# Summing gathered rows with one float32 product in place of three 16-bit products

### What is the reference?

```python
row, col = (edge_index[0], edge_index[1])            # src, dst
messages = jnp.einsum('ei,oi->eo', x[col], W) + b
out = jax.ops.segment_sum(messages * agg_weight, row, num_segments=x.shape[0])
...
x = _layernorm(x + out, axis=-1)
```

### Which lines change?

Rows and selections stay float32, and one float32 product per strip replaces the three products. `rest` and `xl`, their two subtractions and their semaphores go. The selection and the row of numbers that it is compared with become float32; the edge count reads the upper halves of the selection's words as bfloat16. The products now wait themselves for the gathered rows. Lists, strips and the other stages stay.

```diff
--- before.py
+++ after.py
@@ -16,7 +16,7 @@
 
 def gnn_resnorm_kernel(nc, x, src, dst, W, b, agg_weight, hi_scratch, place_scratch, out, most=128):
     f32, i32 = mybir.dt.float32, mybir.dt.int32
-    bf16, f16, f32r = mybir.dt.bfloat16, mybir.dt.float16, mybir.dt.float32r
+    bf16, f16 = mybir.dt.bfloat16, mybir.dt.float16
     ALU, ACT, AX = mybir.AluOpType, mybir.ActivationFunctionType, mybir.AxisListType.X
     P = 128
     N, D = x.shape
@@ -87,7 +87,7 @@
         ident_bf = sb("ident_bf", [P, P], bf16)
         not_earlier = sb("not_earlier", [P, 4, P], bf16)
         iota_nb = sb("iota_nb", [P, NB], f16)
-        iota_win = sb("iota_win", [P, 2 * GN], f16)
+        iota_win = sb("iota_win", [P, 2 * GN])
         iota_hi = sb("iota_hi", [P, HI, 2], bf16)
         part = sb("part", [P, 1])
         part_half = sb("part_half", [P, 1])
@@ -183,15 +183,10 @@
         xt = sb("xt", [P, R, 4, D])
         h = sb("h", [P, R, 4, D])
         y = sb("y", [P, R, 4, D])
-        sel = sb("sel", [P, 2, LISTS, SW], bf16)
-        rest = sb("rest", [P, 2, LISTS, D])
-        xl = sb("xl", [P, 2, LISTS, D], bf16)
-
-        def halves(tile, ring):
-            return tile[:].rearrange("p r k d -> p (r k d)").bitcast(bf16).rearrange(
-                "p (r k d two) -> p r k d two", r=ring, k=LISTS, two=2)
-
-        top, middle = halves(xg, RX), halves(rest, 2)
+        sel = sb("sel", [P, 2, LISTS, SW])
+
+        selh = sel[:].rearrange("p r k n -> p (r k n)").bitcast(bf16).rearrange(
+            "p (r k n two) -> p r k n two", r=2, k=LISTS, two=2)[:, :, :, :, 1]
         aggT = sb("aggT", [P, RO, GN])
         deg = sb("deg", [P, 2, GN], bf16)
         stats = sb("stats", [P, R, 4, 6])
@@ -276,8 +271,6 @@
         s_x = [sem(f"s_x{i}") for i in range(R)]
         s_st = [sem(f"s_st{i}") for i in range(R)]
         s_sel = sem("s_sel")
-        s_upper = sem("s_upper")
-        s_lower = sem("s_lower")
         s_agg = sem("s_agg")
         s_sum = sem("s_sum")
         s_aggc = sem("s_aggc")
@@ -676,22 +669,22 @@
                 def aggregate(g, u, n, period, m, mn):
                     last_group = g == GA - 1
                     q = u % 2
-                    pe.wait_ge(s_lower, min(g + 2, GA) if u % SPAN_G == SPAN_G - 1 else g + 1)
+                    if u % SPAN_G == 0:
+                        pe.wait_ge(s_first[m], 16 * mn + 16)
+                    pe.wait_ge(s_rest[m][u % SPAN_G], (16 * mn + 16) * len([k for k in CLASS[u % SPAN_G] if k]))
                     if u % SPAN_G < SPAN_G - 1:
                         pe.wait_ge(s_sel, LISTS * period + sum(len(c) for c in CLASS[:u % SPAN_G + 1]))
                     elif last_group:
                         pe.wait_ge(s_sel, LISTS * period + LISTS)
                     else:
+                        m1 = (m + 1) % RX
+                        pe.wait_ge(s_first[m1], 16 * mn + (32 if m1 == 0 else 16))
                         pe.wait_ge(s_sel, LISTS * period + LISTS + 1)
                     lists = lists_of(g)
                     at_least(pe, s_aggc, g - 1)
                     for i, (ring, half, k, cols, nodes) in enumerate(lists):
-                        nc.tensor.matmul(AGG[q][:, nodes], top[:, ring, k, :, 1], sel[:, half, k, cols],
-                                         start=(i == 0), stop=False, skip_group_check=True)
-                        nc.tensor.matmul(AGG[q][:, nodes], middle[:, half, k, :, 1], sel[:, half, k, cols],
-                                         start=False, stop=False, skip_group_check=True)
-                        last = nc.tensor.matmul(AGG[q][:, nodes], xl[:, half, k], sel[:, half, k, cols],
-                                                start=False, stop=(i == len(lists) - 1), skip_group_check=True)
+                        last = nc.tensor.matmul(AGG[q][:, nodes], xg[:, ring, k], sel[:, half, k, cols],
+                                                start=(i == 0), stop=(i == len(lists) - 1), skip_group_check=True)
                     last.then_inc(s_sum, 1)
                     if q == 1:
                         at_least(pe, s_degc, g // 2 - 1)
@@ -700,7 +693,7 @@
                             for row, group in ((0, even), (32, odd)):
                                 if i < len(group):
                                     ring, half, k, cols, nodes = group[i]
-                                    last = nc.tensor.matmul(DEG[g // 2 % 2][row:row + 32, nodes], ones_deg[:], sel[:, half, k, cols],
+                                    last = nc.tensor.matmul(DEG[g // 2 % 2][row:row + 32, nodes], ones_deg[:], selh[:, half, k, cols],
                                                             start=(i == 0), stop=(i == len(group) - 1), skip_group_check=True)
                         last.then_inc(s_agg, 2)
 
@@ -969,17 +962,9 @@
                 def select(g, u, n, period, m, mn):
                     dve.wait_ge(s_idx, period + 1)
                     at_least(dve, s_agg, g - (SPAN_G + 2))
-                    mine = CLASS[u % SPAN_G]
-                    lists = slice(mine[0], mine[-1] + 1)
-                    if u % SPAN_G == 0:
-                        dve.wait_ge(s_first[m], 16 * mn + 16)
-                    dve.wait_ge(s_rest[m][u % SPAN_G], (16 * mn + 16) * len([k for k in mine if k]))
-                    V.tensor_tensor(rest[:, m % 2, lists], xg[:, m, lists], top[:, m, lists, :, 1], ALU.subtract).then_inc(s_upper, 1)
-                    for k in mine:
+                    for k in CLASS[u % SPAN_G]:
                         V.tensor_scalar(sel[:, m % 2, k, 0:WIDTH[k]], iota_win[:, WIN[k]:WIN[k] + WIDTH[k]],
                                         now[:, m, k, 1:2], None, ALU.is_equal).then_inc(s_sel, 1)
-                    dve.wait_ge(s_upper, g + 1)
-                    V.tensor_tensor(xl[:, m % 2, lists], rest[:, m % 2, lists], middle[:, m % 2, lists, :, 1], ALU.subtract).then_inc(s_lower, 1)
 
                 def add_x(g, u, n, period, m, mn):
                     dve.wait_ge(s_out, g + 1)
```

### What did one profiled run look like?

One profiled execution on the slowest core, in us unless ns is written; L12 is line 12 of the kernel. 1 busy time (PEld: TensorE's weight loads), 2 busy tenths in 40 slices (PEclk: granted clock), 3 DMA queues, 4 the chain that ended last, 5 costly groups with the idle time before them and its releaser, 6 DMA issues.

```text
span 1289.3 us, 24246 instructions
## 1 busy us (share of the span) xinstructions
PE 889.5 (69%) x7748; PEld 625.9 (49%) x7773; DVE 859.2 (67%) x3868; ACT 655.0 (51%) x1683; POOL 603.3 (47%) x608
## 2 busy tenths in 40 slices
PE   5766766777664576777766786667776767676685
PEld 5533333333332354556655565545565555555564
DVE  7854554554562576667766777667776677766777
ACT  0343434434440355556555565555555556555568
POOL 2344344344437444554445544455444554445520
PEclk9988777777885687887888878788877888878879
DMA  1000000000022244455445544445544554444543
GB/s 52 18 26 18 18 26 18 18 26 18 17 66 67 79 141 152 154 157 154 142 152 152 159 152 145 149 152 157 152 144 152 152 166 146 148 146 152 164 138 136
DMA packets 81228, 141.20 MB, mean 110 GB/s; under 512 B 19552, under 2 KB 20588, under 8 KB 81100
## 3 DMA queue, kind: packets, MB, share of 16 engines
q1 hardware_dynamic: 62476, 110.55, 26.4%
q0 software_dynamic: 18624, 29.08, 9.0%
HBM read 87.64 MB, written 51.93 MB: 108 GB/s over the span
## 4 chain that ended last, share of the span: by engine, by line
PE 51%; issue 19%; DVE 11%; another core or an unknown queue 11%; ACT 6%; DMA 0%; ACTq 0%; POOL 0%; SPq 0%; DVEq 0%; POOLq 0%
PE bank L719 18%; PE bank L646 8%; PE bank L693 5%; PE bank L689 5%; PE bank L691 5%; PE bank L703 5%; PE bank L716 3%; ACT y L1087 2%; ACT oh_s L1053 2%; DVE stats L994 1%; ACT same_hi L1033 1%; DVE oh_hi L770 1%; PE bank L585 1%; DVE sel L979 1%
## 5 line engine op out<-in xcount | busy, mean ns | idle before, releaser
L517 POOL DMA_INDIRECT xg<-in_x,now x441 | 449.6, 1020 | 422.0 <-DVE now L965 288.2
L1087 ACT ACTIVATE y<-h,shift,rstd 128x128 f32<-128x128 f32 x784 | 320.3, 480 | 0.0
L988 DVE SCALAR_TENSOR_TENSOR h<-bank,aw,xt 128x512 f32<-128x512 f32 x196 | 146.5, 747 | 246.1 <-remote 146.8
L719 PE MATMUL bank<-wT,aggT 128*128 128x128 f32 x1568 | 286.8, 338 | 10.8 <-issue 10.7
L719 PEld LDWEIGHTS bank<-wT,aggT 128*128 128x128 f32 x1568 | 243.6, 237 | 45.7 <-issue 29.9
L1074 ACT COPY aggT<-bank 128x512 f32<-128x512 f32 x196 | 112.0, 571 | 274.8 <-remote 192.9
L480 POOL DMA_INDIRECT place_scratch<-word_col,place_row x141 | 140.6, 997 | 181.1 <-DVE place_row L864 127.6
L689 PE MATMUL bank<-sel,xg 128*128 128x308 bf16 (+11 forms) x685 | 188.9, 286 | 25.9 <-DVE xl L982 13.6
L691 PE MATMUL bank<-sel,rest 128*128 128x308 bf16 (+11 forms) x685 | 191.9, 282 | 12.1 <-issue 11.9
L693 PE MATMUL bank<-sel,xl 128*128 128x308 bf16 (+11 forms) x685 | 179.8, 280 | 28.3 <-issue 28.0
L994 DVE BATCH_NORM_STATS2 stats<-h 128x6 f32<-128x128 f32 x784 | 169.2, 277 | 0.2
(11 more groups left out here) (154 smaller groups left out, 1039.3 us busy)
## 6 DMA issues: line engine op xcount, KB each, us to landing
xt<-in_x SPq DMA_DIRECT2D x195, 256.0 KB
out<-y SPq DMA_DIRECT2D x195, 256.0 KB, 2.0
xg<-in_x,now POOLq DMA_INDIRECT x441
hi_row<-hi_scratch SPq DMA_DIRECT2D x50, 128.0 KB
place_scratch<-word_col,place_row POOLq DMA_INDIRECT x141
place_scratch<-scattered SPq DMA_DIRECT2D x1, 441.0 KB, 3.8
scattered<-place_scratch SPq DMA_DIRECT2D x1, 441.0 KB, 3.3
src_rows<-in_src SPq DMA_DIRECT2D x1, 192.0 KB
```

Source lines behind the costliest of these rows:

```text
L517: nc.gpsimd.indirect_dma_start(out=xg[:, m, k], out_offset=None, in_=x, in_offset=bass.IndirectOffsetOnAxis(ap=now[:, m, k, 0:1], axis=0)) ...
L719: last = nc.tensor.matmul(OUT[u % RO][:, nodes[j]], aggT[:, u % RO, nodes[j]], wT[:], start=False, stop=True, skip_group_check=True)
L988: V.scalar_tensor_tensor(h[:, u].rearrange("p j d -> p (j d)"), OUT[u % RO][:], aw[:], xt[:, u].rearrange("p j d -> p (j d)"), ALU.mult, A ...
L1087: nc.scalar.activation(y[:, u, j], h[:, u, j], ACT.Identity, bias=shift[:, u, j:j + 1], scale=rstd[:, u, j:j + 1]).then_inc(s_y, 1)
```

### How fast was the old version?

| what | value |
|---|---|
| median of three runs | 1289.53 us (1287.44 to 1289.84) |
| profiled execution | 1291.1 us, span 1289.3 us |
| TensorE matmul busy | 889.5 us (69%) |
| TensorE weight load busy (overlaps) | 625.9 us (49%) |
| VectorE busy | 859.2 us (67%) |
| ScalarE busy | 655.0 us (51%) |
| GpSimd busy | 603.3 us (47%) |
| mean granted TensorE clock | 0.813 of full speed |

### What was predicted before the run?

TensorE was taken to carry most of the array loop's chain of waits. 1290 + 80 (longer products) - 22 ("issue") - 40 (VectorE's relief) = 1308 us, range 1260 to 1350.

### Did it help?

Slower: a run takes 8.4% more time than it did.

The kernel went from 1289.68 to 1398.45 us (medians of ten runs each): 1.0844 times as long, 95% interval 1.0815 to 1.0872. One of the ten runs of the changed kernel took 1802.9 us and is left out of the ratio. The forecast was 1308 us, at most 1350.

A forecast was written before the change was run, and what follows sets the result against it.

The forecast's parts named there:

- TensorE's products a third to a half longer, +80 us: Array loop: float32 products take 1.35 to 1.5 us per three strips instead of 1.02, adding 65 to 95 us.
- Fewer instructions give back 22 us of "issue": TensorE's queue: 1,370 of some 15,500 instructions go, so an estimated 9% of the 245 us of "issue" goes.
- VectorE's relief gives 40 us, where ScalarE waited for VectorE and TensorE then for ScalarE: Array loop: VectorE loses two subtractions per group, selections widen; of the net saving 40 us are credited to the time.
- the 176 us of the sum: VectorE's work saved by dropping both subtractions: 2 x 0.449 us x 196 groups.
- The selections' growth: VectorE's wider float32 selections were to add perhaps 40 us of work.
- The strongest case for faster: Between TensorE's stalls VectorE's 3 us a group bounds; longer products only fill waits, keep clock up: 1255 us, faster 0.30.

### Why was the prediction wrong?

The main cause of the 109 us is the relief of VectorE, not the float32 product. With VectorE's two subtractions taken away and the three 16-bit products kept, the kernel took 1379 us, 1.081 times the original; with the float32 product put in and the subtractions kept, 1301 us, 1.016 times. Together that is 9.7%, against 8.4% for the whole change. What counts is VectorE's pace against TensorE's: with two of the three 16-bit products left out as well, the kernel without the subtractions took 1296 us (one run), 83 us less.

How a relief slows the kernel: VectorE copies the indices for the next four groups, and this starts nine gathers in a row on GpSimd, 11 us long. Most of the signals that TensorE gives during such a burst reach ScalarE and VectorE late, by up to 8.5 us in the changed kernel, and about three quarters of the late ones only after the burst. VectorE with less to do comes to the copy earlier against TensorE's progress. In the original kernel the bias and residual step (`add_x`) was through twice within 3.9 us of the copy; in the changed one its second run starts 9.6 us after it (3.1 and 9.5 us from the copy to the second start, in the middle of all rounds between 600 and 1200 us), and one more group is left for the time behind the burst. That stretch is slow as well: TensorE stood from about 913.7 to 919.65 and worked at 0.50 of full speed, the 1.2 GHz level, from 918.5 to 926. The original has such stretches behind its bursts too (0.72 from 903.6 to 909.7, 0.55 from 921.4 to 927.1). The view by stages (us, then busy us of TensorE, its weight loads, VectorE, ScalarE and GpSimd; granted clock, DMA share, GB/s):

```profile
905.50:918.50 13.00, 7.74 (x60) 6.28 (x58) 5.69 (x27) 3.92 (x11) 8.55 (x9) 0.89 0.45 129
918.50:926.00 7.50, 6.35 (x32) 5.03 (x33) 5.30 (x27) 6.36 (x17) 0.00 (x0) 0.50 0.42 133
```

The Trainium skill, "TensorE: Matmul & The Clock Gate", section "HAM oscillation — how this bites in real kernels", says of a kernel that waits for DMAs between its groups of matmuls that each such wait sends the engine back to its slow level; the trace agrees, though the wait here is for ScalarE's late copy: 0.89 was granted in the stretch with the burst and 0.50 behind it.

The sum agrees: the 44 bursts between the first and the last copy of indices in the loop took 787.0 us before and 901.2 us after, 2.6 us more each or 114 in all; what lies ahead of them was 10 us shorter and what lies behind 2 us longer, which gives the 107 us of the span. Starting the burst one projection later, with no work removed, brought the changed kernel from 1.084 to 1.032 times the original. Breaking the burst up brought it to 1149 us, 0.90 times.

Point by point:

- *TensorE's products a third to a half longer, +80 us.* The price of the product was nearly right: 672 columns took 1.30 us in float32 at full clock against 1.02 us in three 16-bit products (1.35 to 1.5 forecast). The Trainium skill, "FP8 and Floating Point Precision", section "TensorE Precision Notes", counts four passes for float32; an estimate from that, four passes for three, is 1.33 times the time, and 1.30 over 1.02 is 1.27, so the trace roughly agrees. What failed was to multiply it with TensorE's share of the chain: alone it cost 1.6% (0.7 to 2.5), about 21 us of 1276, and with the gathers spread in both kernels there is no difference to see (1136 us for the original and 1149 for the changed one on another chip, both 0.90 times the original on the same chip). TensorE's busy time rose by 40 us in that run (889.5 to 929.3), so about half of the longer product seems to have fallen into time in which TensorE waited.
- *Fewer instructions give back 22 us of "issue".* The transfers of that queue fell from 63 to 58, as forecast. But what gain this brought no run showed by itself, and reading "issue" as the fetch of instructions had no evidence behind it. The trace of the original ties it to the bursts instead: of TensorE's matmul gaps named "issue" between 600 and 1200 us, 161 us in all, every one lies within a burst of gathers or the 2.5 us behind it, stretches that make up some 80% of the time.
- *VectorE's relief gives 40 us, where ScalarE waited for VectorE and TensorE then for ScalarE.* This is the step that failed, in sign and size: alone it cost 103 us (1379 against 1276). The relief itself was smaller than the 176 us of the sum: without the subtractions VectorE's busy time fell by 135 us (859.2 to 724.4), so their recorded times seem to overlap those of their neighbours. The selections' growth was as forecast, 382 instead of 297 ns each, 37 us over 441 of them; what it did to the time no run shows by itself.
- *The strongest case for faster* (relief and fewer instructions win) rested on the same credit and fell with it.

What could have been seen ahead: 11% of the original's chain already stood under "another core or an unknown queue" in a program on one core, and ScalarE's and VectorE's unnamed waits came about once per burst of gathers (30 and 36 times in some 33 bursts). I left that entry unexplained and gave a relieved engine its freed time as gain.

What stays open is how a burst of gathers holds TensorE's signals: by GpSimd's issuing, by the transfers, or by something that both use. No run separates these, nor the late signals from TensorE's own gaps in the bursts. That the matmuls had ended when the trace says so rests on ends that are modelled; TensorE's standstill and the fall of its clock speak for it.

### What carries over to other kernels?

Ask of a relieved engine what it will start earlier, and what that runs into: here an engine with 45% idle time set the moment of a burst that held the critical engine's signals. Trace an "unknown" share of the chain to the waits behind it, and see whether they repeat with a burst of another engine; if they do, break the burst up before tuning the work around it, since that was worth 10% in both kernels while the change that was studied then made no difference that could be seen. Don't multiply an instruction's price with an engine's share of the chain when other waits of the loop can absorb it.

### What did the runs show of the hardware that was not expected?

During bursts of indirect DMAs, TensorE's semaphore updates in the changed kernel came up to 8.5 us after the recorded end of the matmul, against 0.01 us between bursts; all 125 late ones in 600 us belong to matmuls that ended in a burst. In the sorting stage, where the bursts scatter instead of gather, signals are late too, in most bursts by 2 to 4 us at the most and in some by up to 5.9. Spreading the gathers between projections took 10% off the time of both kernels.

With two subtractions of two SBUF operands on VectorE an indirect DMA took GpSimd 1020 ns on average (981 with the float32 product), without them 954 ns (float32) and 956 ns (16-bit products).
